# A LayerNorm, attention and ternary feed-forward layer: pool sums held behind roundings, fronts of two tiles moved, last pair's rows in other slots, mean negated on ScalarE

**Trace summary.** The page is one execution under the profiler, slowest core; times in us unless marked ns, Lnnn a source line. Parts: engine busy times, 40 slices in busy tenths (PEclk is TensorE's granted clock), DMA queues, the critical chain, the costliest instruction groups (busy, mean ns, idle before and its releaser), DMA issues.

```text
span 1549.8 us, 33889 instructions; the slowest of 8 cores (1539.4 to 1549.8 us)
## 1 busy us (share of the span) xinstructions
PE 1452.4 (94%) x11492; PEld 811.9 (52%) x11492; DVE 1185.9 (77%) x2774; ACT 936.7 (60%) x1992; POOL 408.8 (26%) x232
## 2 busy tenths in 40 slices
PE   3699999999999999979899999999999999999997
PEld 2466776666766666633344444444444444444443
DVE  2377889888788888778878777878787778778763
ACT  3567887777777767647644664465546544644560
POOL 2322224333334444866310111011101110111011
PEclk9799999999999999999999999999999999999998
DMA  9667878787875666445256336533652354346414
GB/s 292 216 164 226 232 222 237 219 230 182 216 204 149 188 191 192 110 122 125 36 133 146 64 97 143 130 66 104 150 121 65 115 150 96 74 131 150 94 38 128
DMA packets 284188, 230.52 MB, mean 149 GB/s; under 512 B 238192, under 2 KB 238320, under 8 KB 284016
## 3 DMA queue, kind: packets, MB, share of 16 engines
q1 hardware_dynamic: 279408, 211.57, 53.9%
q0 software_dynamic: 4608, 16.78, 2.7%
HBM read 137.07 MB, written 33.55 MB: 110 GB/s over the span
## 4 chain that ended last, share of the span: by engine, by line
PE 59%; DVE 14%; issue 7%; DMA 7%; ACT 5%; SPq 4%; POOL 3%; DVEq 0%; POOLq 0%; ACTq 0%
PE f L212 26%; PE av L212 11%; PE sc L212 10%; PE tB L212 5%; PE tA L212 4%; DMA stg<-w2t 3%; DVE fhc L253 3%; ACT hq L228 3%; DVE hb L245 2%; POOL xln L235 2%; SPq L198 2%; SPq L207 2%; DVE msc L483 2%; DMA wst<-wqkv 1%; ACT hbuf L228 1%
## 5 line engine op out<-in xcount | busy, mean ns | idle before, releaser
L228 ACT ACTIVATE hbuf<-hb 128x512 f32<-128x512 f32 x256 | 154.2, 623 | 242.2 <-DVE hb L245 241.8
L228 ACT ACTIVATE probs<-msc,cells 128x256 bf16<-128x256 f32 (+1 forms) x512 | 250.3, 490 | 82.6 <-DVE cells L483 82.1
L212 PE MATMUL f<-xlnT,wqkv_sb 128*128 128x128 bf16 x4096 | 257.8, 222 | 17.8 <-DMA xlnT<-xln 8.7
L212 PEld LDWEIGHTS f<-xlnT,wqkv_sb 128*128 128x128 bf16 x4096 | 239.1, 100 | 32.0 <-issue 31.8
L212 PE MATMUL sc<-W1q,xlnT 128*128 128x512 fp8e4 x1008 | 229.5, 381 | 8.9 <-DVE hb L245 8.6
L212 PE MATMUL f<-W1q,xlnT 128*128 128x512 fp8e4 x1040 | 235.6, 379 | 0.0
L253 DVE TENSOR_REDUCE fhc<-hbuf 128x1 f32<-128x1024 f32 x128 | 153.8, 1215 | 93.0 <-ACT hbuf L228 93.0
L228 ACT ACTIVATE hq<-hbuf,konst,fhc 128x1024 f16<-128x1024 f32 x128 | 157.4, 1230 | 101.4 <-DVE fhc L233 97.9
L483 DVE CUSTOM_DVE_ANT_0 msc<-sc,masks 128x256 f32<-128x256 f32 (+1 forms) x512 | 182.3, 413 | 45.2 <-PE sc L212 39.6
L235 POOL TENSOR_SCALAR xln<-xr,lnc 128x1024 bf16<-128x1024 f32 x32 | 122.5, 3829 | 281.1 <-ACT lnc L228 276.4
L235 POOL TENSOR_SCALAR xr<-xr,nmean 128x1024 f32<-128x1024 f32 x32 | 37.7, 1179 | 595.0 <-DMA xr<-x1sp 593.7
(11 more groups left out here) (103 smaller groups left out, 2015.9 us busy)
## 6 DMA issues: line engine op xcount, KB each, us to landing
stg<-w1t SPq DMA_DIRECT2D x64, 512.0 KB, 6.7
stg<-w2t SPq DMA_DIRECT2D x64, 512.0 KB, 5.8
xr<-x1sp SPq DMA_DIRECT2D x64, 512.0 KB, 5.1
xr<-xc SPq DMA_DIRECT2D x32, 512.0 KB, 4.4
x1sp<-xr POOLq DMA_DIRECT2D x32, 512.0 KB, 6.6
y<-xr SPq DMA_DIRECT2D x64, 256.0 KB, 2.9
wst<-wqkv SPq DMA_DIRECT2D x24, 512.0 KB, 17.8
wst<-wout SPq DMA_DIRECT2D x8, 512.0 KB, 20.3
```

What stands on the lines that cost most here:

```text
L212: return op("pe", lambda e: e.matmul(out=out, lhsT=lhsT, rhs=rhs, start=start, stop=stop), waits, sig)
L228: return op("act", lambda e: e.activation(out=out, in_=in_, func=func, **kw), waits)
```

**Timings so far.**

| what | value |
|---|---|
| time, median of 3 runs | 1558.01 us (1553.8 to 1647.04) |
| profiled execution, its own time | 1551.37 us |
| its span, slowest core (core 3) | 1549.8 us |
| spans of the 8 cores | 1539.4 to 1549.8 us |
| TensorE busy | 1452.4 us, 94% of the span |
| VectorE busy | 1185.9 us, 77% |
| ScalarE busy | 936.7 us, 60% |
| GpSimd busy | 408.8 us, 26% |
| GpSimd, centring of a front (xr), 128x1024 f32 | 1179 ns each |
| TensorE's waits from 640 to 832 us | 18.3 us in 9 waits, among them 2.1 us for the last tile's attn |

**Computes.**

```python
x = x + attn(layernorm(x), w_qkv, w_out)       # 16 heads of 64, causal, window of 128
x = x + ffn(layernorm(x), W1, b1, W2, b2)      # hidden width 4096

def bitlinear(x, W, b):
    w_scale = clip(mean(abs(W)), 1e-5)
    Wq = clip(round(W / w_scale), -1, 1) * w_scale
    x_scale = clip(max(abs(x), axis=-1), 1e-5)
    xq = clip(round(x * (127 / x_scale)), -128, 127) * (x_scale / 127)
    return xq @ Wq.T + b
# ffn: bitlinear, exact gelu, bitlinear. x is float32, 16 x 2048 x 1024.
```

**Modification.**

- The sums X3 of the tile before the last wait for the rounding of tile 0's front, the sums X4 for that of tile 1, X7 for that of tile 3 instead of tile 2. A token that has not been set when the call is made is no wait.
- The front of tile 1 (front_max, front_q, xt) moves from the last step of the last attention tile to its steps 0 and 1; that of tile 3 moves from behind the first product of tile 1 into it, behind its third block. X7 moves behind that stage. The small cells of the fronts have four buffers, not two.
- The rows of the last pair of tiles (load_xo) go into the two slots of the fronts, are loaded one pair earlier, and their bias and the activation sums of that pair are done within the pair before.
- S5 of the first pair is made one block earlier.
- ScalarE makes the negative of the mean times the reciprocal deviation, by one more small operation to a tile, and GpSimd's layer norm operation is multiply and add, where it was multiply and subtract.

```diff
--- before.py
+++ after.py
@@ -79,7 +79,7 @@
     rsum = sb("rsum", 2 * nt, F32)
     cells = [sb("cells0", 48, F32), sb("cells1", 48, F32)]
     lnc = [sb("lnc0", 18, F32), sb("lnc1", 18, F32)]
-    fqc = [sb("fqc0", 8, F32), sb("fqc1", 8, F32)]
+    fqc = [sb("fqc%d" % i, 8, F32) for i in range(4)]
     fhc = [sb("fhc%d" % i, 10, F32) for i in range(4)]
     absc = sb("absc", 64, F32)
 
@@ -352,14 +352,15 @@
             c = lnc[t % 2]
             b = act(c[:, 14:15], c[:, 13:14], AF.Ln,
                     [tok("mv", t), tok("konst")], bias=c_eps)
+            n = act(c[:, 17:18], c[:, 12:13], AF.Copy, scale=-1.0)
             b = act(c[:, 15:16], c[:, 14:15], AF.Exp, [b], scale=-0.5)
-            tk["ln", t] = act(c[:, 16:17], c[:, 12:13], AF.Identity, [b],
+            tk["ln", t] = act(c[:, 16:17], c[:, 17:18], AF.Identity, [n, b],
                               scale=c[:, 15:16])
 
         def xln_(t):
             c = lnc[t % 2]
             tk["xln", t] = ts("pool", xln, xr[t % 5], c[:, 15:16], c[:, 16:17],
-                              ALU.mult, ALU.subtract,
+                              ALU.mult, ALU.add,
                               [tok("ln", t), tok("x", t),
                                tok("xlnT", t - 1)])
 
@@ -728,12 +729,18 @@
                               [tok("spill", t)] + w)
 
 
+        def xo(t):
+            return x1f[t % 2] if t >= nt - 2 else x1o[t % 2]
+
         def load_xo(t):
             s = t % 2
             w = ([tok("spill", nt - 2 + t), tok("sq", nt - 2 + t)] if t < 2
                  else [tok("y", t - 2, 0), tok("y", t - 2, 1)])
-            tk["xo", t] = dma("sp", x1o[s], x1_d[t * T:(t + 1) * T, :],
-                              d_x1[2 + s], [tok("spill", t)] + w)
+            if t >= nt - 2:
+                w = [tok("xq", t)]
+            tk["xo", t] = dma("sp", xo(t), x1_d[t * T:(t + 1) * T, :],
+                              d_x1[s if t >= nt - 2 else 2 + s],
+                              [tok("spill", t)] + w)
 
         b1s = [b1q] + [b1b[:, i * D:(i + 1) * D] for i in range(3)]
 
@@ -755,14 +762,15 @@
                              ALU.add, waits=[tok("x1", t), tok("nmean", t)])
 
         def add_bias(t):
-            x = x1o[t % 2]
+            x = xo(t)
             tk["xbias", t] = tt("pool", x, x, b2b, ALU.add,
-                                [tok("b2"), tok("xo", t), tok("S5", t // 2)])
+                                [tok("b2"), tok("xo", t), tok("S5", t // 2)
+                                 if t < nt - 2 else None])
 
         def front_max(t):
-            c = fqc[t % 2]
+            c = fqc[t % 4]
             a = red(c[:, 0:1], x1f[t % 2], ALU.max,
-                    [tok("xc", t), tok("hb", t - 2, 7)], absv=True)
+                    [tok("xc", t), tok("hb", t - 4, 7)], absv=True)
             a = ts("dve", c[:, 1:2], c[:, 0:1], rstd2[:, t:t + 1], 1e-5,
                    ALU.mult, ALU.max, [a, tok("rstd2", t)])
             r = recip(c[:, 2:3], c[:, 1:2], [a])
@@ -942,7 +950,7 @@
             tk[name, p] = v
 
         def xhalf(t, n):
-            return x1o[t % 2][:, n * 512:(n + 1) * 512]
+            return xo(t)[:, n * 512:(n + 1) * 512]
 
         def store(t, n):
             tk["y", t, n] = dma("sp", y_d[t * T:(t + 1) * T,
@@ -1173,20 +1181,21 @@
                     xt(0)
                     for i in range(1, 5):
                         load_bias(i)
-                wsum("pool", "X3", c)
+
+                wsum("pool", "X3", c, [tok("xq", 0)])
             if late:
+                if c == 0:
+                    front_max(1)
                 if c == 1:
                     load_x1(2)
+                    front_q(1)
+                    xt(1)
+                    load_x1(3)
                 if c == 2:
                     for u in range(4):
                         gelu(0, u)
                     front_pool(2)
-                if c == 3:
-                    front_max(1)
-                    front_q(1)
-                    xt(1)
-                    load_x1(3)
-                wsum("pool", "X4", c)
+                wsum("pool", "X4", c, [tok("xq", 1)])
         ufree[0] = ufree[1] = tok("TTR", nstep - 1)
         av_pe(nstep - 1)
         for u in (4, 5):
@@ -1237,12 +1246,16 @@
 
         def sums(p):
             def mid(u):
-                n = {1: "S1", 2: "S6", 3: "S2", 4: "S7", 6: "S5"}.get(u)
+                n = {1: "S1", 2: "S6", 3: "S2", 4: "S7", 5 if p == 0 else 6:
+                     "S5"}.get(u)
                 if n is not None:
                     asum(p, n)
             return mid
 
         def after_first(u):
+            if u == 2:
+                front_max(3)
+                front_q(3)
             if u == 3:
                 for h in range(2):
                     resid(lt, h, av[:, h * 512:(h + 1) * 512])
@@ -1252,14 +1265,12 @@
                 spill(lt)
 
         front_pool(3)
+        w1_stage(1, True, after_first)
         for c in range(4):
-            wsum("pool", "X7", c, [tok("V", lt, 1), tok("xq", 2)])
-        w1_stage(1, True, after_first)
+            wsum("pool", "X7", c, [tok("V", lt, 1), tok("xq", 3)])
         for r in range(4):
             tq(0, r)
         load_xo(0)
-        front_max(3)
-        front_q(3)
         xt(3)
         for c in range(4):
             wsum("pool", "X6", c, [tok("O", lt, 1), tok("AV", nstep - 1),
@@ -1284,9 +1295,12 @@
                 load_xo(2 * p + 1)
                 load_x1(a + 2)
                 load_x1(b + 2)
-            else:
+            elif not last:
                 load_xo(2 * p)
                 load_xo(2 * p + 1)
+            if p == np_ - 2:
+                load_xo(nt - 2)
+                load_xo(nt - 1)
             if not last:
                 if more:
                     front_pool(a + 2)
@@ -1297,9 +1311,8 @@
                         tq(1, r)
                 w1_stage(b, True, None if p else sums(0), lambda: first(p))
             else:
-                for u in range(8):
-                    sums(p)(u)
-                first(p)
+                prod(p, "M4")
+                into(p, "M4")
             if p == 1:
                 ln2_rstd(nt - 4, nt)
             if not last:
@@ -1333,9 +1346,19 @@
                         tq(a, 2)
                         tq(a, 3)
                     store(2 * p, 1)
+                    if p == np_ - 2:
+                        add_bias(nt - 2)
+                        add_bias(nt - 1)
+                        asum(p + 1, "S1")
                 if n == "M6":
                     store(2 * p + 1, 1)
+                    if p == np_ - 2:
+                        asum(p + 1, "S6")
+                        asum(p + 1, "S2")
             store(2 * p, 0)
+            if p == np_ - 2:
+                asum(p + 1, "S7")
+                asum(p + 1, "S5")
         QUEUE["sp"].append(([tok("y", t, n) for t in (nt - 2, nt - 1)
                              for n in range(2)], None, None, 0))
```

**Estimate beforehand.** With TensorE busy for 94% of the span, only its waits could pay. The terms 4.5 + 1.5 + 2 + 1.5 + 8.7 + 4 = 22 us, off about 1556, gave 1534 us, range 1522 to 1549.

**Effect.** Change in run time: -2.4%.

The changed kernel takes 1519.85 us (median of 4 runs, 1516.34 to 1646.3), the kernel before 1556.83 us (median of 4). The ratio is 0.9761 with a 95% interval of 0.9731 to 0.9791: it is faster by 2.4%, or 37 us. (The high ends of both ranges are executions in which the cores of one die had a lower granted clock; all ratios here leave such executions out.) The forecast was 1534 us.

The account below looks back on a forecast made before the run.

Parts of the forecast that it names:

- the choice of operation: GpSimd's layer norm in attention: the operation, not two per-row operands, makes it 3829 ns against 1118 ns; chance 60%.
- the layer norm was priced by TensorE's own waits for it: Attention: one 4.9 us wait shrinks by 2.7 us, three for xlnT (6.4 us) by perhaps 4; 4 of 6.7 us counted.
- The start: Attention's first tiles: the 13.8 us wait is covered by weight loads, the 4.9 us one shrinks by 2.7 us.
- The end: Last pair's rows loaded a pair earlier remove TensorE's 6.23 us wait and the slow 16 matmuls behind it: 8.7 us.
- The middle: Tile 0's rounding: 4.5 us idle, 1.5 slow matmuls; tile 1's front: 2 us; earlier bias: 1.5 us; tile 3's front: 0.
- The way to end slower that was named: Tile 3's front and pushed weight sums slow ScalarE and VectorE in four unpaired stages by some 7 us each: 1562 us.

**Why the prediction was wrong.**

**The direction was right, and so was the choice of operation; the size was not.** 1534 us were forecast, from 1522 to 1549, and 1519.85 us measured. A gain of 22 us was summed up, and 37 us came.

**Main cause of the measured outcome.** GpSimd's layer norm operation takes 1205 ns as multiply and add, where multiply and subtract took 3829 ns, and with it the normalized rows of every tile leave for TensorE 2.6 us earlier. The new form alone, put into the kernel before, makes it 23.5 us faster (1527.29 against 1550.71 us, ratio 0.9848, interval 0.9812 to 0.9883). Without it, all other parts together give 9.0 us (ratio 0.9942).

**The step that failed: the layer norm was priced by TensorE's own waits for it.** The forecast took from the attention half only the waits that the profile puts down to the normalized rows, 2.7 us at the start and some 4 of 6.4 us for the transposed rows, 6.7 us, and counted 60% of them, since the fast form was not certain. The form was fast, so without the doubt the price would have been 6.7 us, and 22.9 us came: the last attention tile's first matmul starts at 620.1 us, and at 643.0 before. What was wrong is the rule that an earlier operation gives back no more than the waits that name it. The attention half had almost no slack behind this operation. One tile of the kernel before (core 3; start, busy time):

```profile
577.91 3.78 POOL L235 TENSOR_SCALAR xln<-xr,lnc 128x1024 bf16<-128x1024 f32 x1 [0.77 <-ACT lnc L228]
...
581.83 1.22 SPq L207 DMA_TRANSPOSE xlnT<-xln  x1
...
583.10 1.04 SPq L198 DMA_DIRECT2D stg<-w2t  x2
...
585.14 1.95 PE L212 MATMUL f<-xlnT,wqkv_sb 128*128 128x128 bf16 x32
...
589.02 1.11 POOL L235 TENSOR_SCALAR tern<-stg,wsc 128x1024 bf16<-128x1024 f32 x1 [5.12 <-DMA stg<-w2t]
...
590.24 0.43 DVE L235 TENSOR_SCALAR tern<-tern 128x1024 bf16<-128x1024 bf16 x1 [1.51 <-POOL tern L235]
...
591.90 0.51 ACT L228 ACTIVATE probs<-msc,cells 128x256 bf16<-128x256 f32 x1 [1.65 <-DVE cells L483]
```

The transpose is issued at 581.83 us and TensorE begins with its rows at 585.14, 3.3 us later, while such a transpose takes 3.1 us to land (median in the trace). No wait is recorded at 585.14, and yet a later transpose would have moved it. All cores show it: from the fifth tile on, the rows were used 0.26 us after they had landed (median of 28 tiles on 8 cores; none came sooner than 0.24 us), and 3.04 us after in the changed kernel. The weight loads stand behind the transpose in the same queue (583.10), GpSimd waits 5.12 us for one of them, VectorE 1.51 us for GpSimd, and the softmax on ScalarE 1.65 us for VectorE. None of these waits names the layer norm. Between the first weight matmuls of the fifth and of the last tile TensorE stood still for 24.2 us, and in the changed kernel for 8.9 (medians of the cores), but only 6.5 of the 24.2 us stood right in front of the first use of a tile's rows. The same place of the kernel after (core 4):

```profile
559.39 1.19 POOL L235 TENSOR_SCALAR xln<-xr,lnc 128x1024 bf16<-128x1024 f32 x1
...
560.72 1.23 SPq L207 DMA_TRANSPOSE xlnT<-xln  x1
...
562.00 1.06 SPq L198 DMA_DIRECT2D stg<-w2t  x2
...
567.03 1.68 PE L212 MATMUL f<-xlnT,wqkv_sb 128*128 128x128 bf16 x27
```

From the issue of the transpose to its use it is now 6.3 us. Over all cores and tiles from the fifth on, the median is 3.57 us before and 6.31 us after.

**Which way the late operation cost, by the runs.** With the fast operation and a 2.7 us operation behind it, so that only GpSimd's queue is held, the kernel took 1533.44 us (ratio 0.9900), 8 us over the fast one alone. When the transpose also waited for that second operation it took 1560.72 us (ratio 1.0045), 22 us more: the early start of the transpose is the larger part. With the early transpose and only the weight loads made late, the last attention tile began 7.6 us later than with GpSimd's queue held alone, with the transpose late as well 25.4 us, so by difference about 18 us are the rows' own way to TensorE, and 7.6 us the loads behind it (no run has late rows with early loads). A second explanation, that the gain came from GpSimd keeping off VectorE's ports, is bounded by the run with the held queue, where GpSimd was busy for as long as before (1.19 + 2.71 against 3.78 us to a tile): 8 us at most, together with the held queue itself, as far as the second operation stands for the slow one.

**The start: right in kind, a little more.** The layer norm of tile 2 was priced at 2.7 us, and tile 2 begins 3.6 us earlier.

**The end: right.** The forecast took 8.7 us for the last pair's rows, 6.2 us of wait and 2.5 us of slow matmuls. (It set 5.89 us of busy time against 3.45 us, the distance of two such groups' starts; by busy time the group takes 3.62 us, which makes it 2.3 us.) The stretch from the turn of the second pair of tiles to the end is 8.7 us shorter in the traces (722.1 against 730.8), and the kernel with this part alone is 7.4 us faster (ratio 0.9952, interval 0.9929 to 0.9974). In the kernel before the granted clock was 0.60 over the 5.9 us after that wait, a mean between the lower of TensorE's levels (1.2 GHz) and the higher, and 1.00 over the 7 us behind them (windows; busy times, then the clock):

```profile
1533.50:1539.40 5.90, 5.83 (x17) 2.20 (x18) 3.87 (x6) 0.00 (x0) 0.00 (x0) 0.60 0.12 44
1539.40:1546.40 7.00, 6.96 (x33) 2.94 (x30) 2.16 (x3) 0.00 (x0) 0.00 (x0) 1.00 0.21 77
```

**The middle: overrated, and part of it moved to a new place.** The forecast gave it 9.5 us: 6 us for the rounding beside the weight sum, 2 us for the last attention output, 1.5 us for an earlier bias. The rounding fell from 4.90 to 0.74 us. Between the last attention tile's beginning and its output projection 4.5 us came (49.2 against 53.7), and the next stretch, up to the turn of the second pair, lost 1.8 us (118.0 against 116.2): 2.7 us in all. TensorE's waits in the two stretches fell by more, on core 3 from 21.5 us (640 to 832 us; the table ahead of the prediction has 18.3 for the same nine waits) to 14.1. Two things stand in the traces where the rest was expected, though no run prices them. The wait for a transposed attention output grew, on core 4 from 3.8 to 5.2 us and on core 3 from 1.3 to 2.1 us. And the weight sums that were held back ended later and met the first activation sum. The timeline of the kernel after (core 4):

```profile
699.27 22.75 POOL L919 TENSOR_TENSOR X<-W2q,X 128x2048 fp8e4<-128x2048 fp8e4 x6
...
718.13 7.17 DVE L240 TENSOR_TENSOR SX<-HT,HT 128x2048 bf16<-128x2048 bf16 x1
...
722.02 2.21 POOL L235 TENSOR_SCALAR xr<-xr,nmean 128x1024 f32<-128x1024 f32 x2
...
725.89 1.21 DVE L240 TENSOR_TENSOR SX<-HT,HT 128x2048 bf16<-128x2048 bf16 x1
726.11 6.03 PE L212 MATMUL f<-W1q,xlnT 128*128 128x512 fp8e4 x16 [4.40 <-DVE hb L245]
```

The same place of the kernel before (core 3):

```profile
734.23 7.60 POOL L911 TENSOR_TENSOR X<-W2q,X 128x2048 fp8e4<-128x2048 fp8e4 x2
741.69 1.23 DVE L240 TENSOR_TENSOR SX<-HT,HT 128x2048 bf16<-128x2048 bf16 x1
```

An addition of VectorE that takes 1.23 us took 7.17 us while GpSimd's sums ran, and on each of the eight cores 7.15 to 7.17 us. Before, the sums ended just as it began; after, they end 3.9 us behind its start. It did not end with them either: GpSimd went on at once with two centrings (722.02 to 724.23), and the addition ended at 725.30, 1.07 us later, on every core 1.07 or 1.08 us after GpSimd's last operation. So it got through only when GpSimd's unbroken row of operations was over. The slow rounding before shows the same: it ran from 659.73 to 664.63 us, over a centring and this sum, and ended 0.55 us after the sum, in a time that is 0.75 us by itself:

```profile
660.27 3.81 POOL L911 TENSOR_TENSOR W2q<-W2q 128x2048 fp8e4<-128x2048 fp8e4 x1
```

Behind the addition TensorE waits 4.40 us, and its next 16 matmuls take 6.03 us and not 3.62. This is the same trouble that the change takes away from tile 0's rounding. No run undid it alone, so what it costs the whole kernel is not measured. The Trainium skill (GPSIMD Engine Reference, Specifications) says that GpSimd shares its SBUF interfaces with VectorE and contends with VectorE instructions that have two SBUF inputs or run in a two-port mode. The trace agrees, with 7.17 against 1.23 us for an addition with two such inputs. The rounding, with 4.90 against 0.75 us, has one such input; whether it runs in a two-port mode no run here shows.

**The way to end slower that was named did not come about.** It was that the moved front and the weight sums slow four stages of the first tiles by 7 us each. The stretch that holds most of those stages lost 1.8 us.

**What to carry to other kernels.**

Price an operation that feeds a transfer by the slack between the landing and the use, and not by the waits that name it: 3.3 us from issue to use, with 3.1 us to land, is a chain without slack, though its use shows no wait. In an in-order DMA queue ask also what stands behind the transfer that waits. And when a GpSimd operation is held back to free VectorE, look for the VectorE operation that it will run beside next, and for the length of GpSimd's whole row of operations there, not of one.

**What the runs showed of the hardware that was not expected.**

GpSimd's operation with two operands per row takes 1.19 us as multiply and add and 3.78 us as multiply and subtract, on the same 128x1024 tile from float32 to bfloat16 (medians); multiply and subtract from float32 to float32 took 2.71 us for 704 columns, which is about the same to a column (2.71 / 704 = 3.8 ns, 3.78 / 1024 = 3.7 ns). Both forms have two operands per row, so it is the second operation that costs. The Trainium skill (GPSIMD Engine Reference, Elementwise — side-by-side cycle accounting) gives 1.03 cycles for each element to the smallest loop bodies, and the same page (Specifications) has the clock at 1.2 GHz; worked out for 1024 columns that is an estimate of 0.88 us. The form with addition comes near it, the one with subtraction does not, and there the measurement decides.

Two kinds of VectorE operations made no visible progress beside GpSimd until GpSimd paused, even over several of its operations in a row. The eight additions of 7.15 to 7.17 us (one on each core) ended 1.07 or 1.08 us after GpSimd's last operation, and the other 376 such additions of the changed kernel, which ran beside no GpSimd operation, took 1.21 to 1.23 us. In the kernel before, the 16 roundings that met a GpSimd operation took 0.97 to 5.07 us and each ended 0.55 or 0.56 us after GpSimd's last one; the other 240 took 0.75 or 0.76 us.

A chain at its edge is nearly linear in lateness, in the two pairs of runs that show it: 0.28 us more between the layer norm's start and the issue of the transpose (4.20 against 3.92 us), with the landing unchanged, went with 9.1 us more over 27 attention tiles, from the fifth on (536.9 against 527.8 us; 27 x 0.28 is 7.6). With the weight loads put ahead of the late transpose it was issued 1.46 us later and took 2.91 us longer to land, which is 118 us in 27 tiles, and 100.6 us came (637.5 against 536.9 us).
